# Attention on TensorE: a step's matmuls in two groups instead of three

### What does this kernel compute?

```python
x = _layernorm(x + _L0_attn_ref(x, W_in, b_in, W_out, b_out))
x = _layernorm(x + _L0_xattn_ref(x, ctx, ctx))     # 4 batches x 16 heads
x = _layernorm(x + _L0_ffn_ref(x, U, V, W1, b1, W2, b2))

# inside _L0_xattn_ref, over chunks of 512 keys:
scores = einsum('bhqd,bhkd->bhqk', q, kj) * SCALE
scores = where(causal, -inf, scores)
new_m = maximum(m, scores.max(-1))
exp_c = exp(scores - new_m)
new_s = s * exp(m - new_m) + exp_c.sum(-1)
out = out * (s / new_s) * exp(m - new_m) + einsum('bhqk,bhkd->bhqd', exp_c / new_s, vj)
```

### What was edited?

A step goes from three groups to two. The first group has two pieces of maxima and scores, then the mask, then five of the nine value pairs; the second has the third piece, its mask and four pairs. The second score matmul now always counts s_ready, the mask counts a semaphore of its own, s_masked, and ScalarE waits for the one that fits the piece. No instruction of computation is added or dropped.

```diff
--- before.py
+++ after.py
@@ -796,6 +796,7 @@
         cleared, consts = c.sem("at_cleared"), c.sem("at_consts")
         m_ready, m_read, m_done = c.sem("at_m_ready"), c.sem("at_m_read"), c.sem("at_m_done")
         t_ready = c.sem("at_t_ready")
+        s_masked = c.sem("at_s_masked")
         s_ready, w_full_ready = c.sem("at_s_ready"), c.sem("at_w_full_ready")
         w_hi_ready, w_lo_ready = c.sem("at_w_hi_ready"), c.sem("at_w_lo_ready")
         pv_done, o_ready = c.sem("at_pv_done"), c.sem("at_o_ready")
@@ -927,9 +928,12 @@
                 def weights(n, p):
 
                     act.wait_ge(w_lo_ready, n * STEPS + p + 1)
-                    for x, (j, _, first, last, at) in enumerate(s_pieces[p]):
+                    for x, (j, part, first, last, at) in enumerate(s_pieces[p]):
                         slot, start = p * EACH + x, max(first, j * P)
-                        act.wait_ge(s_ready, n * S_SLOTS + slot + 1)
+                        if part == 0:
+                            act.wait_ge(s_masked, n * STEPS * 2 + p * 2 + (1 if x == 0 else 2))
+                        else:
+                            act.wait_ge(s_ready, n * S_SLOTS + slot + 1)
                         act.activation(w_full[:, p, at + start:at + last], ps_s[slot % 2][:, start - first:last - first],
                                        ACT.Exp, scale=DH ** -0.5).then_inc(w_full_ready, 1)
                     act.wait_ge(w_full_ready, n * S_SLOTS + (p + 1) * EACH + 2)
@@ -1003,24 +1007,24 @@
                         pe.wait_ge(rest_loaded[u], turn2 * 32 + 32)
                         pe.wait_ge(shift_loaded[u], turn2 * 16 + 16)
                     mm = pe.matmul(out, k_rest[:, u, keys], q_shift[:, u, first:last], start=False, stop=part > 0)
-                    if part > 0:
-                        mm.then_inc(s_ready, 1)
+                    mm.then_inc(s_ready, 1)
 
                 def mask_scores(h, p, x):
                     j, part, first, last, _ = s_pieces[p][x]
                     if part == 0:
                         pe.matmul(ps_s[(p * EACH + x) % 2][:, j * P - first:(j + 1) * P - first], ident16[:, :],
-                                  mask_k[:, :], start=False, stop=True).then_inc(s_ready, 1)
+                                  mask_k[:, :], start=False, stop=True).then_inc(s_masked, 1)
 
                 def value_units(p):
 
                     return [(i, j) for i in range(p, TPB) for j in (p, TPB - 1 - p) if j <= i]
 
-                def values(h, p, third):
+                def values(h, p, half):
 
                     n, a, u, _, turn2 = h
                     units = value_units(p)
-                    for i, j in units[len(units) * third // EACH:len(units) * (third + 1) // EACH]:
+                    cut = len(units) * 5 // 9
+                    for i, j in units[cut:] if half else units[:cut]:
                         if (i, j) == units[0]:
                             pe.wait_ge(w_lo_ready, n * STEPS + p + 1 + STEPS)
                             if p == 0:
@@ -1042,15 +1046,17 @@
                     for p in range(STEPS):
                         late = (h, p - LAG) if p >= LAG else (before, p - LAG + STEPS) if before else None
                         soon = after if p < 2 else after2
-                        for x in range(EACH):
-                            if soon:
-                                maxima(soon, (p + 2) % STEPS * EACH + x)
-                            scores(h, p, x)
-                            if p == 2 and x == 0 and after:
-                                transposed_maxima(after)
-                            mask_scores(h, p, x)
+                        for half, group in enumerate(((0, 1), (2,))):
+                            for x in group:
+                                if soon:
+                                    maxima(soon, (p + 2) % STEPS * EACH + x)
+                                scores(h, p, x)
+                                if p == 2 and x == 0 and after:
+                                    transposed_maxima(after)
+                            for x in group:
+                                mask_scores(h, p, x)
                             if late:
-                                values(*late, x)
+                                values(*late, half)
 
                 pe.sem_inc(pv_done, STEPS)
                 pe.wait_ge(consts, CONSTS)
@@ -1061,8 +1067,8 @@
                     maxima(second_head, slot)
                 heads(pe, period)
                 for p in range(STEPS - LAG, STEPS):
-                    for third in range(EACH):
-                        values(last_head, p, third)
+                    for half in range(2):
+                        values(last_head, p, half)
 
             @block.vector
             def _(dve):
```

### What does the profiler show before the change?

The page is one execution under the profiler, slowest core; times in us unless marked ns, Lnnn a source line. Parts: engine busy times, 40 slices in busy tenths (PEclk is TensorE's granted clock), DMA queues, the critical chain, the costliest instruction groups (busy, mean ns, idle before and its releaser), DMA issues. The chain is left out here.

```text
span 3296.4 us, 56890 instructions
## 1 busy us (share of the span) xinstructions
PE 3109.4 (94%) x18944; PEld 2580.5 (78%) x18944; DVE 1972.2 (60%) x3804; ACT 1095.4 (33%) x1697; POOL 1373.9 (42%) x685
## 2 busy tenths in 40 slices
PE   6999999994999999999599999999987999999997
PEld 4888888884888888888477777777776888888886
DVE  4555555554333333333477777777764888888887
ACT  3322222223122122122277777777761000000000
POOL 2654555451232232232277777777762222222221
PEclk9999999996999999999799999999998999999998
DMA  6665555554333333332566666666675111112111
GB/s 215 220 217 207 199 201 204 205 186 153 115 121 110 120 121 114 123 118 89 138 170 169 171 168 166 163 169 170 171 222 216 70 65 64 70 59 75 58 70 38
DMA packets 261911, 469.69 MB, mean 142 GB/s; under 512 B 84048, under 2 KB 150224, under 8 KB 261584
## 3 DMA queue, kind: packets, MB, share of 16 engines
q1 hardware_dynamic: 185632, 400.17, 39.5%
q10 hardware_dynamic: 71600, 51.91, 4.7%
q0 software_dynamic: 4608, 16.78, 1.3%
HBM read 308.75 MB, written 159.78 MB: 142 GB/s over the span
## 5 line engine op out<-in xcount | busy, mean ns | idle before, releaser
L952 POOL TENSOR_TENSOR at_w_lo<-at_w_full,at_w_hi 128x1152 f16<-128x1152 f32 x256 | 610.9, 2386 | 283.7 <-ACT at_w_hi L937 282.2
L933 ACT ACTIVATE at_w_full<-at_ps_s 128x512 f32<-128x512 f32 (+3 forms) x768 | 364.8, 486 | 251.3 <-PE at_ps_s L1012 170.8
L1034 PE MATMUL at_ps_o<-at_v_parts,at_w_hi 128*128 128x195 bf16 x2304 | 410.0, 248 | 0.0
L1032 PE MATMUL at_ps_o<-at_v_parts,at_w_lo 128*128 128x130 bf16 x2304 | 391.8, 223 | 1.4 <-POOL at_w_lo L952 1.4
L982 PE MATMUL at_ps_m<-at_k_twice,at_q_split 128*128 128x512 f32 (+2 forms) x768 | 332.6, 435 | 36.0 <-DMA at_k_twice<-k_hi_d 21.9
L1080 DVE CUSTOM_DVE_ANT_0 at_masked<-at_ps_m,at_mask_q 128x384 bf16<-128x384 f32 (+3 forms) x512 | 267.5, 523 | 129.8 <-PE at_ps_m L982 92.5
L71 PE MATMUL pr_ps_q<-pr_xt_hi,pr_w_hi 128*128 128x256 f32 x1024 | 294.3, 287 | 28.4 <-DVE pr_w_lo L718 28.4
L1427 DVE SCALAR_TENSOR_TENSOR ff_vx<-ff_h_x,ff_w 128x1024 bf16<-128x1024 f32 x256 | 315.5, 1232 | 4.5
L937 ACT ACTIVATE at_w_hi<-at_w_full 128x1152 f16<-128x1152 f32 x256 | 298.1, 1164 | 8.1
L72 PE MATMUL pr_ps_q<-pr_xt_lo,pr_w_hi 128*128 128x256 f32 x1024 | 291.7, 285 | 0.0
L73 PE MATMUL pr_ps_q<-pr_xt_hi,pr_w_lo 128*128 128x256 f32 x1024 | 291.6, 285 | 0.0
(11 more groups left out here) (153 smaller groups left out, 7347.2 us busy)
## 6 DMA issues: line engine op xcount, KB each, us to landing
at_k_twice<-k_hi_d SPq DMA_DIRECT2D x128, 256.0 KB, 5.3
v_parts_d<-kv_cv_parts SPq DMA_DIRECT2D x32, 780.0 KB, 6.7
at_v_parts<-v_parts_d SPq DMA_DIRECT2D x64, 390.0 KB, 3.1
kv_xt_raw<-in_x_t SPq DMA_DIRECT2D x32, 512.0 KB, 5.5
kv_w_raw<-in_ctx_t SPq DMA_DIRECT2D x32, 512.0 KB, 6.9
kv_w_raw<-in_ctx_v SPq DMA_DIRECT2D x32, 512.0 KB, 6.8
k_hi_d<-kv_ck_hi SPq DMA_DIRECT2D x32, 512.0 KB, 2.7
k_lo_d<-kv_ck_lo SPq DMA_DIRECT2D x32, 512.0 KB, 3.1
```

What stands on the lines that cost most here:

```text
L933: act.activation(w_full[:, p, at + start:at + last], ps_s[slot % 2][:, start - first:last - first], ACT.Exp, scale=DH ** -0.5).then_inc(w_ ...
L952: pool.tensor_tensor(w_lo[:, p, :], w_full[:, p, :], w_hi[:, p, :], ALU.subtract).then_inc(w_lo_ready, 1)
L1032: pe.matmul(o_tile(i, VLESS), w_lo[:, p, at:at + P], v_parts[:, u, j, 0:VLESS], start=opens, stop=False, skip_group_check=True)
L1034: mm = pe.matmul(o_tile(i, VCOLS), w_hi[:, p, at:at + P], v_parts[:, u, j, :], start=False, stop=j == min(i, TPB // 2), skip_group_check=True)
```

### How fast was the old version?

| What | Before |
|---|---|
| Median of 3 runs | 3299.6 us (3295.56 to 3301.42) |
| Profiled execution, its time / its span | 3298.08 us / 3296.4 us |
| Granted TensorE clock, mean | 0.976 |
| PE / DVE / ACT / POOL busy over the span | 94% / 60% / 33% / 42% |
| L982 maxima, 768 matmuls, mean of one | 435 ns |
| L1001 first score matmul, 768, mean of one | 346 ns |
| L1034 second matmul of a value pair, 2304, mean of one | 248 ns |

### What did the forecast say?

The prediction took TensorE's in-order queue to bound the attention stage; longer waits less saved turns gave 0.30 to 0.38 us a head, 19 to 24 us over some 62 heads, hence 3320 us, range 3298 to 3338.

### Faster or slower?

The edit cost 0.75% of the run time.

The kernel with two groups takes 3328.3 us (median of 5 runs, 3320.48 to 3329.22) against 3301.42 us for the kernel before (5 runs, 3295.56 to 3307.49). The ratio is 1.0075, with a 95% interval of 1.0056 to 1.0093. The profiled execution has a span of 3324.1 us against 3296.4 us, and the granted clock is 0.977 against 0.976 (1.00 in both from 1700 to 2300 us), so the clock plays no part.

A forecast was written before the change was run, and what follows sets the result against it.

The forecast's parts named there:

- TensorE's queue sets the pace: Attention stage: TensorE never runs dry for long, and the order of its queue is what counts; no size given.
- The wait behind the transpose: Step 2, between transposed maxima and next maxima: mask and three value pairs leave the gap, 0.48 us more waiting per head.
- One pair moved ahead of step 2's first maxima: Step 2: one value pair now precedes the first maxima and fills part of a wait there, 0.14 us gained per head.
- Step 0: Before the third maxima, behind VectorE's normalisation: one value pair less in between means another 0.14 us of waiting per head.
- The saved turns: One 16-bit to 32-bit switch dropped per step, 0.05 to 0.09 us each; two of four count, saving 0.10 to 0.18 us.
- The sum: Per head: 0.48 - 0.14 + 0.14 - (0.10 to 0.18) = 0.30 to 0.38 us; over some 62 heads 19 to 24 us.
- The way it could have ended faster: VectorE answers sooner, or all four turns count at 0.09 us: about 3285 us; chance of faster 0.08.

### Why was the prediction right, and which term was off?

**The main cause.** The change made the kernel slower because it took the value matmuls away from behind the transposed maxima of step 2. The next maxima need VectorE's shift row, and that round trip takes 0.72 us from the start of the transpose, in the mean over the heads before and after alike, whether a mask and three pairs stand in it or nothing. Before, a mask and three value pairs, about 0.48 us, were done in it; after, nothing, and the matmul pipe stood still for the shift row 0.45 us in every head. With step 2 alone put back to three groups the kernel took 3300.15 us, as the kernel before (ratio 0.9999, 0.9988 to 1.001), against 3328.3 us with the whole change.

**TensorE's queue sets the pace, and its order counts.** This held. TensorE was busy for 96% of the time from 1700 to 2300 us after the change. With the same matmuls in the same two groups, only cut so that the mask and five pairs stand behind the transpose, the kernel took 3297.14 us, 31.2 us less than with the change. The Trainium skill, in "TensorE: Matmul & The Clock Gate", section "Step-by-step: what each phase is for", says that weight loads may be pulled ahead but matmuls stay in program order. The trace agrees: with the shift row outstanding no later matmul came forward, and the pipe was idle for 0.47 us ahead of the next maxima, at 1902.39 us.

**The wait behind the transpose, put at 0.48 us a head.** Right in size. The stretch from step 1's third maxima to step 2's second kept its 2.61 us (means over 44 heads before and 43 after, here and below), and the mask and three pairs that had filled the round trip made the one up to step 3's first maxima longer, from 2.18 to 2.66 us: 0.48 us.

**One pair moved ahead of step 2's first maxima, put at 0.14 us gained.** Right: the wait of the weight load there fell from 0.37 to 0.22 us a head.

**Step 0, put at 0.14 us a head.** The step was that one pair less ahead of the third maxima only lengthens the wait for VectorE's normalisation. Right: the stretch from the first maxima to the third holds one pair less and kept its 2.40 us, so the pair is paid for behind it. With step 0 alone put back to three groups the stretch after that one fell from 3.04 to 2.90 us, 0.14 us, and the kernel took 3316.39 us, 11.9 us less; 0.14 us over 62 heads is 9 us, and the difference is within the spread of the runs.

**The saved turns, put at 0.05 to 0.09 us each, two of four on the path.** A turn is the change from 16-bit value matmuls back to 32-bit ones. That two do not count held: the stretches with the normalisation and with the transpose kept their 2.40 and 2.61 us. The price was too high, and this is the term that was mis-sized. Step 3, which only lost a turn, went from 3.08 to 3.05 us; the stretch that lost step 1's turn, with as many pairs as before, from 3.09 to 3.04 us. So the two turns brought 0.07 us (before rounding) instead of 0.10 to 0.18 us. The upper price, 89 ns between the mean of the maxima and that of the first score matmul, left out the overlap ahead of it: maxima behind a turn start 0.03 us after the start of the value matmul ahead of them, where another value matmul starts 0.08 us after (medians of the kernel before, 1700 to 1920 us). 0.05 of the 0.09 us is given back there.

**The sum.** Predicted 0.30 to 0.38 us a head and 3320 us; the heads lost 0.40 us (13.35 to 13.76 us), which is 0.48 - 0.14 + 0.14 - 0.07 but for rounding. The pair that fills the wait in step 2 and the one lost in step 0 cancel, so nearly the whole loss is that of step 2. Of the 8 us between 3320 and 3328.3 us the overpriced turns make some 4 us, against the middle of the range; the kernel before took 1.8 us more beside this result than in the runs that the forecast started from, and the rest is no more than the spread of the runs (3320.48 to 3329.22 us).

**The way it could have ended faster**, at about 3285 us if VectorE answered sooner or if all four turns counted at 0.09 us each, did not come about: the round trip kept its 0.72 us, and two turns counted. The second condition would not have given that time either: 0.48 - 0.36 = 0.12 us a head is still slower, by some 7 us. A gain from fewer groups does exist, where no round trip stands in the way: with steps 0 and 2 left in three groups, and 1 and 3 in two, the kernel took 3289.84 us, 0.9975 (0.996 to 0.999) of before. By the starts of the maxima most of it is the pair that fills the wait ahead of step 2, 0.14 us a head, and 0.04 us is step 1's turn.

### What carries over to other kernels?

In an engine's queue that runs in order, filler (work that waits for nothing) between a result and the matmul that waits for the answer was worth its whole length here, up to that of the round trip: a mask and three pairs fitted into its 0.72 us, a mask and five pairs made it 0.82 us. Before regrouping, list the waits of that engine and count the filler in each. Regroup only the steps without such a wait: here the same grouping cost about 28 us in step 2 and 12 us in step 0, and gained about 11 us against the kernel before where it was kept to steps 1 and 3. And price a saving by the distance between starts: the difference of mean durations of pipelined matmuls, 0.09 us, was more than twice the 0.03 to 0.04 us that a turn brought. Compare means over many heads, or heads at the same place of the loop: the first stretch of a head runs from 2.3 to 2.5 us in one and the same kernel.

### What did the runs show that had not been expected?

With the mask and five pairs put behind the transpose, still in two groups, the wait for the shift row was gone as meant, but another of 0.23 us a head came up a step later: two maxima issued close together, and the next soon after, let VectorE fall behind by one reduction. VectorE is busy for only 70% of the time from 1700 to 2300 us after the change, and yet its order of work set the waits found here.

The weight loads of the 32-bit maxima last 188 ns in the median and those of the 16-bit pairs 98 ns in the mean. The Trainium skill, in "TensorE: Matmul & The Clock Gate", section "Weight-path perf modes — Fast Weight Load (FWL) and DoubleRow", says that the faster load is on for 128 weights of a type that is not FP32. The trace agrees in direction. Whether the longer load is what a turn costs was not tested: the change drops turns, but no load.
